# Group 0 in two halves over two queues, weights in pieces, and a new order of GpSimd's work

### What does this kernel compute?

```python
e = stack([tbl_f[ids[:, f]] for f in range(39)], axis=1)     # 512 x 39 x 16
def cin(X0, Xi, W, b):                                       # W: 128 x (39 * fields of Xi)
    return einsum('hjk,bjd,bkd->bhd', W.reshape(H, 39, -1), X0, Xi) + b[None, :, None]
x1 = cin(e, e, W0, b0); x2 = cin(e, x1, W1, b1); x3 = cin(e, x2, W2, b2)
z = concatenate([x.sum(axis=2) for x in (x1, x2, x3)], axis=1)
h = concatenate([z, dense_ctx], axis=1)
y = relu(relu(h @ W_top1 + b_top1) @ W_top2 + b_top2) @ W_top3
```

### What does the change do?

Group 0 is gathered, stored, loaded and multiplied in two halves of 16 samples (256 columns each), gathered as eighths of five fields; the stores and some of the loads are issued on ScalarE's queue. The weights `w1` come in ten pieces on ScalarE's queue, five before and five after the first half's rows. The second half's products move to GpSimd, its first layer into body 0. GpSimd gathers groups 0 and 1 ahead of the bodies (0 to 2 before); its order is new in all bodies, and bodies 1 and 2 have their own orders.

```diff
+HB = GB // 2
+HC = GC // 2
+EQ, EF = 8, 5
+ACT_EIGHTHS = (6, 4)
+ACT_FETCH = 4
 MIDDLE = dict(m=[1.4 + 4.6 * c for c in range(NCH)], x1=(29.6, 30.6), o=[21, 30, 40, 50], e=24.5,
-              n=[4.5, 14.5, 24.5, 34.5], g=[3 + 1.5 * i for i in range(QF)], p=[20 + 2.2 * c for c in range(NCH)],
-              q=[], r=[12.5, 22.5, 32.5, 42.5], kinds=KINDS)
-FIRST = dict(MIDDLE, m=[9 + 3.2 * c for c in range(NCH)], q=[0.1 * c for c in range(NCH)],
-             g=[13, 15, 17, 19, 23, 25, 27, 29, 33, 34], p=[35 + 0.5 * c for c in range(NCH)])
+              n=[4.5, 14.5, 24.5, 34.5], g=[(13 + i, 5 + i, 2) for i in range(5)] + [(23 + i, i, 3) for i in range(5)],
+              p=[(3 + c, 2 + c, 1) for c in range(5)] + [(34 + c, c, 2) for c in range(2)],
+              r=[12.5, 22.5, 32.5, 42.5], kinds=KINDS, h=None)
+FIRST = dict(MIDDLE, m=[25.5 + 1.45 * c for c in range(NCH)], x1=(35, 36),
+             h=dict(e=5, e_act=5.7, p=[1 + 0.5 * c for c in range(NCH)], m=[6.5 + c for c in range(NCH)],
+                    x1=(13.3, 14.2)),
+             g=[(13 + i, i, 2) for i in range(5)] + [(33 + i, 5 + i, 2) for i in range(5)],
+             p=[(23 + c, c, 1) for c in range(NCH)])
+SECOND = dict(MIDDLE, m=[15.5 + 2.2 * c for c in range(NCH)], ...
+THIRD = dict(MIDDLE, m=[7.4 + 3.6 * c for c in range(NCH)], ...
...
         def _(sp):
+            sp.dma_start(ids_h_sb[:, :, :].rearrange("p h i -> p (h i)"), ids_h).then_inc(s_ids_h, 16)
+            sp.dma_start(first_h_sb[:, :], first_h).then_inc(s_ids_h, 16)
...
-            sp.dma_start(w0a_raw, w0a).then_inc(s_w0, 16)
-            sp.dma_start(w0b_raw, w0b).then_inc(s_w0, 16)
-            sp.dma_start(w1_raw, w1).then_inc(s_w1, 16)
+            def fetch_half(h):
+                cols = slice(h * HC, (h + 1) * HC)
+                sp.dma_start(emb_t[0:NF, 0, cols], ...
+                sp.dma_start(xa[0:PP, 0, cols], half_pairs(h, 19, 0)).then_inc(s_ab_h[h][0], 16)
+                for c in range(NCH if h else ACT_FETCH):
+                    sp.dma_start(xb[0:PP, 0, c, cols], half_pairs(h, XBASE[c], 1)).then_inc(s_ab_h[h][c], 16)
-            sp.wait_ge(s_rows[0], 16 * QF)
-            spread(0, 0)
-            sp.wait_ge(s_zero, 1)
-            sp.wait_ge(s_xt, 96)
-            fetch(0, 0)
+            for h in range(2):
+                sp.wait_ge(s_rows_h[h], 16 * EF)
+                spread_eighths(sp, h, range(ACT_EIGHTHS[h]), 19)
+                sp.wait_ge(s_zero, 1)
+                sp.wait_ge(s_xt_h[h], 12 * 16)
+                fetch_half(h)
             sp.wait_ge(s_rows[1], 16 * QF)
             spread(1, 1)
-            sp.wait_ge(s_xt, 2 * 96)
-            fetch(1, 1)
             sp.wait_ge(s_embs, 1)
             diagonal(0, 0)
+            sp.wait_ge(s_xt, 96)
+            fetch(1, 1)
...
         def _(pe):
-            pe.wait_ge(s_w1hi, 6)
+            pe.wait_ge(s_w1hi, 2)
...
-            transposes(0, 0, y[YB - 1])
+            transposes_half(0)
             for c in range(NCH):
-                first_layer(0, 0, c)
-            pe.wait_ge(s_embs, 1)
+                first_layer_half(0, c)
...
         def _(act):
-            act.wait_ge(s_w1, 16)
-            for k in range(NS):
-                c = slice(k * 512, k * 512 + len(fields_of(k)) * H)
-                nc.scalar.copy(w_hi[:, c], w1_raw[:, c]).then_inc(s_w1hi, 1)
-            fields_out(0, 0, y[YB - 1])
-            x1_out(0, 0)
+            act.wait_ge(s_ids_h, 32)
+            act.dma_start(w0a_raw, w0a).then_inc(s_w0, 16)
+            act.dma_start(w0b_raw, w0b).then_inc(s_w0, 16)
+            weights(0, 5)
...
+            high_parts(0, 2)
+            spread_rest(0)
+            high_parts(2, 5)
+            act.wait_ge(s_xt_h[0], 12 * 16)
+            for c in range(ACT_FETCH, NCH):
+                act.dma_start(xb[0:PP, 0, c, 0:HC], half_pairs(0, XBASE[c], 1)).then_inc(s_ab_h[0][c], 16)
+            weights(5, NS)
+            spread_rest(1)
+            fields_half(0)
+            x1_half(0)
+            high_parts(5, NS)
...
         def _(dve):
+            low_parts(0, 5)
             for c in range(NCH):
-                dve.wait_ge(s_ab[0][c], 32 if c == 0 else 16)
-                product(nc.vector, 0, c).then_inc(s_prod_first, 1)
-            x1_low(0, 0)
+                dve.wait_ge(s_ab_h[0][c], 32 if c == 0 else 16)
+                product_half(nc.vector, 0, c).then_inc(s_prod_h[0], 1)
+            low_parts(5, 6)
+            x1_low_half(0)
+            low_parts(6, NS)
...
         def _(pool):
+                    elif kind == "I":
+                        pool.wait_ge(s_ab_h[1][i], 32 if i == 0 else 16)
+                        product_half(nc.gpsimd, 1, i).then_inc(s_prod_h[1], 1)
...
             pool.wait_ge(s_ids, 32)
-            for g in range(3):
-                for i in range(QF):
-                    gather(g, g % 2, i)
+            for i in range(QF):
+                gather(1, 1, i)
```

More of the change, by code:

```diff
@@ L83, in pe_order @@
     steps += [(m, ("M", c, 0)) for c, m in enumerate(at["m"])]
+    if at["h"]:
+        steps += [(at["h"]["e"], ("H", 0, 0))] + [(m, ("I", c, 0)) for c, m in enumerate(at["h"]["m"])]
     return steps + [(s, ("O", t, 0)) for t, s in enumerate(at["o"])]
@@ L90, in act_order @@
     steps += [(at["e"] + 0.5, ("E", 0, 0)), (at["x1"][0], ("X", 0, 0))]
+    if at["h"]:
+        steps += [(at["h"]["e_act"], ("H", 0, 0)), (at["h"]["x1"][0], ("J", 0, 0))]
     return steps + [(s + O_ACT, ("O", t, 0)) for t, s in enumerate(at["o"])]
 def pool_order(at):
-    return [(x, (kind.upper(), i, 0)) for kind in "gpqr" for i, x in enumerate(at[kind])]
+    steps = [(x, ("G", i, ahead)) for x, i, ahead in at["g"]] + [(x, ("P", c, ahead)) for x, c, ahead in at["p"]]
+    if at["h"]:
+        steps += [(x, ("I", c, 0)) for c, x in enumerate(at["h"]["p"])]
+    return steps + [(x, ("R", t, 0)) for t, x in enumerate(at["r"])]
 def in_bodies(order):
@@ L107, in sort @@
         return [(mine, what) for x, mine, what in sorted(steps)]
-    return {"first": sort(own(FIRST) + late(MIDDLE)), "middle": sort(own(MIDDLE) + late(MIDDLE)),
+    return {"first": sort(own(FIRST) + late(MIDDLE)), "second": sort(own(SECOND) + late(MIDDLE)),
+            "third": sort(own(THIRD) + late(MIDDLE)), "middle": sort(own(MIDDLE) + late(MIDDLE)),
             "last": sort([(x, True, what) for x, what in order(LAST)] + late(MIDDLE))}
@@ L123, with order_of @@
 POOL_ORDER = in_bodies(pool_order)
+ORDER_OF = {0: "first", 1: "second", 2: "third", NG - 1: "last"}
+def order_of(g):
+    return ORDER_OF.get(g, "middle") if isinstance(g, int) else "middle"
 BANKED = {kind: [(what, own) for own, what in steps if what[0] in "LOEN"]
@@ L153, in tile_chain @@
 def tile_chain(g, t):
-    own = [what for mine, what in CHAIN[body_of(g)] if mine and what[0] != "X" and what[1] == t]
-    after = [what for mine, what in CHAIN["middle"] if not mine and what[0] != "X" and what[1] == t]
+    own = [what for mine, what in CHAIN[body_of(g)] if mine and what[0] in "DV" and what[1] == t]
+    after = [what for mine, what in CHAIN["middle"] if not mine and what[0] in "DV" and what[1] == t]
     return own if body_of(g) == "last" else own + after
@@ L186, in loads, with build @@
 def loads(g, par, each):
-    return count(g, each // 2, each if par == 0 else each // 2)
-def build(nc, table, ids, first_row, ident_in, w0a, w0b, w1, w2, b0, b1, b2,
+    return count(g, each // 2, 0 if par == 0 else each // 2)
+def build(nc, table, ids, first_row, ids_h, first_h, ident_in, w0a, w0b, w1, w2, b0, b1, b2,
           wt1, wt1c, bt1, wt2, bt2, wt3, ctx_t, xt, out):
@@ L228, in build @@
         idx = sb("idx", [P, 2, QF], I32)
+        ids_h_sb = sb("ids_h_sb", [P, 2, EF], I32)
+        first_h_sb = sb("first_h_sb", [P, EF], I32)
+        idx_h = sb("idx_h", [P, 2, EF], I32)
         ident = sb("ident", [P, P])
@@ L239, in build @@
         s_const = sem("s_const")
+        s_b1r = sem("s_b1r")
         s_w0 = sem("s_w0")
-        s_w1 = sem("s_w1")
+        s_w1 = [sem(f"s_w1_{k}") for k in range(NS)]
         s_w1hi = sem("s_w1hi")
@@ L246, in build @@
         s_zero = sem("s_zero")
+        s_ids_h = sem("s_ids_h")
+        s_idx_h = sem("s_idx_h")
+        s_rows_h = [sem("s_rows_h0"), sem("s_rows_h1")]
+        s_xt_h = [sem("s_xt_h0"), sem("s_xt_h1")]
+        s_ab_h = [[sem(f"s_ab_h{h}_{c}") for c in range(NCH)] for h in range(2)]
+        s_embt_h = [sem("s_embt_h0"), sem("s_embt_h1")]
+        s_unit_h = sem("s_unit_h")
+        s_embs_h = sem("s_embs_h")
+        s_l0_h = sem("s_l0_h")
+        s_x1hi_h = sem("s_x1hi_h")
+        s_prod_h = [sem("s_prod_h0"), sem("s_prod_h1")]
+        s_x1_h = sem("s_x1_h")
         s_w0sum = sem("s_w0sum")
@@ L320, in bank, with spread_eighths, half_pairs, half_rows @@
             return y[bank_number(g, what, own)]
+        def spread_eighths(eng, h, eighths, base):
+            for i, q in enumerate(eighths):
+                n = EF if base or q < EQ - 1 else EF - 1
```

(232 more changed lines are left out.)

34 lines of the change are left out of this document (30 added, 4 removed).

### Where does the old version spend its time?

One profiled execution on the slowest core, in us unless ns is written; L12 is line 12 of the kernel. 1 busy time (PEld: TensorE's weight loads), 2 busy tenths in 40 slices (PEclk: granted clock), 3 DMA queues, 4 the chain that ended last, 5 costly groups with the idle time before them and its releaser, 6 DMA issues.

```text
span 664.1 us, 11748 instructions
## 1 busy us (share of the span) xinstructions
PE 633.3 (95%) x2502; PEld 457.1 (69%) x2502; DVE 547.1 (82%) x1357; ACT 483.7 (73%) x1695; POOL 404.6 (61%) x490
## 2 busy tenths in 40 slices
PE   0589999999999999999999999999999999999998
PEld 0257767777777777777777777777777777766563
DVE  2468888988898989898989889888989898888741
ACT  0347868787878778787878787877778787986742
POOL 5778877776858494858576776858492531122420
PEclk9999999999999999999999999999999999999999
DMA  7464242314140404031221314140404000600000
GB/s 214 110 168 103 59 117 46 93 15 125 14 124 9 127 7 128 7 100 36 66 71 42 95 18 119 14 123 9 129 7 130 2 5 0 239 5 1 0 1 0
DMA packets 66834, 44.52 MB, mean 67 GB/s; under 512 B 47457, under 2 KB 50401, under 8 KB 66546
## 3 DMA queue, kind: packets, MB, share of 16 engines
q1 hardware_dynamic: 61682, 42.85, 22.3%
q0 software_dynamic: 5120, 1.32, 2.9%
HBM read 40.89 MB, written 1.94 MB: 64 GB/s over the span
## 4 chain that ended last, share of the span: by engine, by line
PE 84%; POOL 7%; DVE 3%; issue 3%; DMA 2%; SPq 1%; ACT 0%; DVEq 0%; POOLq 0%
PE y L482 20%; PE y L483 19%; PE y L484 19%; PE ps_x L469 12%; PE y L490 5%; POOL rows L789 4%; POOL xb L684 2%; PE y L558 2%; PE y L537 2%; DVE acc L718 2%; DVE acc L727 1%; PE y L579 1%; PE y L569 1%; PE y L567 1%; PE y L568 1%
## 5 line engine op out<-in xcount | busy, mean ns | idle before, releaser
L625 ACT ACTIVATE y<-y,embs 128x128 f32<-128x128 f32 x1286 | 351.7, 354 | 69.8 <-PE y L484 68.2
L482 PE MATMUL y<-w_hi,x_hi 128*128 128x512 f32 (+1 forms) x640 | 301.6, 471 | 2.7 <-issue 1.6
L718 DVE SCALAR_TENSOR_TENSOR acc<-y,embs,acc 128x128 f32<-128x128 f32 x954 | 270.2, 345 | 15.8 <-PE y L484 0.5
L727 DVE TENSOR_TENSOR acc<-y,acc 128x512 f32<-128x512 f32 x322 | 222.0, 690 | 48.2 <-ACT y L625 32.8
L483 PE MATMUL y<-w_lo,x_hi 128*128 128x512 f32 (+1 forms) x640 | 247.6, 387 | 0.0
L484 PE MATMUL y<-w_hi,x_lo 128*128 128x512 f32 (+1 forms) x640 | 246.5, 385 | 0.0
L789 POOL DMA_INDIRECT rows<-in_table,idx x160 | 153.6, 960 | 55.7 <-issue 40.4
L482 PEld LDWEIGHTS y<-w_hi,x_hi 128*128 128x128 f32 x640 | 120.2, 188 | 56.0 <-issue 11.8
L483 PEld LDWEIGHTS y<-w_lo,x_hi 128*128 128x128 f32 x640 | 120.5, 188 | 44.0 <-issue 21.9
L803 POOL TENSOR_TENSOR halves<-acc 128x256 f32<-128x256 f32 x64 | 47.2, 737 | 148.8 <-DVE acc L718 135.8
L484 PEld LDWEIGHTS y<-w_hi,x_lo 128*128 128x128 f32 x640 | 120.2, 188 | 24.0
(11 more groups left out here) (59 smaller groups left out, 219.9 us busy)
## 6 DMA issues: line engine op xcount, KB each, us to landing
xb<-xt SPq DMA_DIRECT2D x112, 234.0 KB
xa<-xt SPq DMA_DIRECT2D x16, 234.0 KB
rows<-in_table,idx POOLq DMA_INDIRECT x160, 2.5
outer<-in_w SPq DMA_DIRECT2D x1, 2496.0 KB, 13.4
xb<-in_w SPq DMA_DIRECT2D x1, 2496.0 KB, 10.5
embd<-embs SPq DMA_DIRECT2D x128, 10.0 KB
xt<-rows SPq DMA_DIRECT2D x80, 20.0 KB, 1.6
emb_t<-xt SPq DMA_DIRECT2D x16, 78.0 KB
```

The costliest lines, as they stand in the source:

```text
L482: nc.tensor.matmul(o[:, 0:n], hi, w_hi[:, c], start=True, stop=False)
L625: last = nc.scalar.mul(to[:, c], ps[:, c], embs[:, par, t, f:f + 1])
L718: nc.vector.scalar_tensor_tensor(out=a[:, c], in0=ps[:, c], scalar=embs[:, par, t, f:f + 1], in1=a[:, c], op0=ALU.mult, op1=ALU.add).then_ ...
L727: nc.vector.tensor_tensor(a[:, 0:n], ps[:, 0:n], a[:, 0:n], ALU.add).then_inc(s_chain, 1)
```

### What were the times without the change?

| | |
|---|---|
| median of 3 runs | 666.6 us (666.16 to 669.62) |
| profiled execution, its own time | 666.01 us |
| its span in the trace | 664.1 us |
| TensorE matmul busy | 633.3 us, 95% |
| VectorE busy | 547.1 us, 82% |
| ScalarE busy | 483.7 us, 73% |
| GpSimd busy | 404.6 us, 61% |
| granted TensorE clock | full in all 40 slices |
| chain that ended last | PE 84%, POOL 7%, DVE 3%, issue 3%, DMA 2% |

### Did it help?

New time over old: 1.0167, so slower.

The changed kernel took 678.41 us (median of 4 runs, 677.53 to 680.35), the kernel before 667.21 us in the same comparison: a ratio of 1.0167, 95% interval 1.013 to 1.0203. It is 11.2 us slower. The profiled execution took 680.35 us, with a span of 678.5 us and a mean granted clock of 0.98; the other runs show 0.985 to 0.987.

The account below looks back on a forecast made before the run. TensorE was taken to set the end. A first weighted product 12 us earlier, less 2 us of first layer, 1 to 2 of bank waits and 0 to 2 of GpSimd waiting, gave net 8 us: 658.5 us, range 653.5 to 664.

Parts of the forecast that it names:

- the change acts only at the start and just behind it: TensorE is busy all 160 us from 180 to 340 us, so gain only at the start, loss only by gaps after.
- GpSimd's part costs 0 to 2 us: GpSimd's second-half and group 1 products come after 15 gathers, near 29.99 us as before: 0 to 2 us of waiting.
- The sentence on how it could end slower: Rows of groups 1 and 2 reach TensorE a few microseconds late in each of three bodies: 670 us; slower 0.07.
- the forecast's sum: First weighted product 12 us earlier, less first-layer time, bank waits and GpSimd waiting given back: net 8 us.
- the first weighted product starts 12 us earlier, at 28.5: Group 0's first product with the field weights moves from 40.28 to about 28.5 us, 12 us earlier.
- The term of the gathers: At group 0's start, five of ten gathers leave the serial path: 6.2 us gained.
- The half's fewer bytes: Group 0's first half loads half the bytes: about 3 us of the 6.9 gained.
- The term of the weights: Group 0's rows wait behind half the weights only: 2 to 3 us gained, an estimate.
- casts still to do cost 1 to 2 us of bank waits in the first body: ScalarE and VectorE start the body with casts still to do: 1 to 2 us of bank waits given back.
- the second half gives back 2 us: Second half's first layer lies inside TensorE's full stretch: seven matmuls of about half of 592 ns, 2 us with transposes.

Follow-up runs that it names:

- the three costs mended: The changed kernel with GpSimd's order moved earlier, weight pieces 5 to 9 held back and unread matmuls filling TensorE's gaps ahead of slot 0: 668.39 us, ratio 1.0001.

### Why was the prediction wrong?

The prediction was 658.5 us, with 0.78 for faster; measured were 678.41, 1.0167 times the kernel before. The main cause is GpSimd's new order of gathers and products in the first bodies: with that order alone moved earlier, and everything else of the change kept, the kernel took 671.4 us, 7.0 less; and with the order put into the old kernel, without halves, it took 675.6 us, 7.6 more than the old kernel in the same runs (there the new positions of the first layer came with it). The order is not the whole miss: 671.4 us is still 13 over the forecast, because the start brought 4.8 us instead of 12, and that was spent again in the first bodies.

**That the change acts only at the start and just behind it** held. From body 4 to body 15 (a body is the run of one group's 40 slots) the changed kernel runs 12.7 us behind without moving, with TensorE busy 159.96 us of 160.

**That GpSimd's part costs 0 to 2 us** is the step that failed most. The forecast looked only at when group 1's rows leave GpSimd, which was near enough (its last gather began at 31.21 us, before at 29.99), and took the rest of the new order as harmless. TensorE waited 5.2 us on GpSimd's products, in three places, by two mechanisms. GpSimd works through its steps in order, and a tile's sum that waits for VectorE blocks the products placed behind it: at 57 us it stood 1.7 us at such a sum, and TensorE waited 1.55 us for group 1's first product. And with one group fewer gathered ahead, rows came late: the gathers of group 4 ended at 144 us, with 13 us of stores and loads still to come before the first product, so TensorE waited 2.55 us. For group 3 it waited 1.07 us; a sum and late loads both stand ahead of that product, and which of them held it was not separated. The sentence on how it could end slower, that the rows of groups 1 and 2 come late in three bodies, for 670 us with a chance of 0.07, named one of the two mechanisms and the number of bodies, but not the groups: group 1's rows were in time, and group 2's first layer waited for no product.

**The clock** has no term in the forecast's sum, so that a gap was to cost its own length. After two of the waits the granted clock fell to 0.5, its 1.2 GHz level: its mean is 0.58 from 62 to 66 us and 0.52 from 158 to 164. With the gaps, those of the start too, filled by matmuls whose results nothing reads, it was 1.00 in both stretches and from 30 to 38 us, and the kernel took 675.7 us: the low clock cost about 2.7 us. It makes the loss larger, but the old kernel with the new order was 7.3 us behind at body 4 with the clock full up to there.

**That the first weighted product starts 12 us earlier, at 28.5**, came to 4.8, at 35.45. The term of the gathers was right: the first portion's last gather ends at 10.5 us instead of 17.5, a gain of 6.9 where 6.2 were summed. The term of the weights, a gain of 2 to 3 us, failed: the rows' first store followed 4.0 us after that gather, before 2.9. The half's fewer bytes, summed at 3 us, gave 1.5 us from the first store to the first product, and 0.4 of that was lost again up to the last product: VectorE's products of half the columns took 6.7 us from first to last, those of all columns before 6.3, each waiting on its loads. Five pieces of `w1` that went out on ScalarE's queue beside these loads were in their way: held back until the loads had landed they left the products 3.2 us and the start 2.3 us earlier. The Trainium skill says in "DMA: Bandwidth & Descriptors", section "Issuing engines are not separate DMA queues", that DMAs of all issuing engines run on the same 16 DMA engines and interleave; the trace agrees, with four of the seven loads issued on SyncE's queue and the DMA engines 96% busy from 24 to 30 us. Another 2.0 us were lost between the last product and the first weighted product, which lie 5.0 us apart instead of 3.1: TensorE's clock was at 0.5 from 26 us on, and on VectorE the sixth weight piece's low part (34.31 us) stood ahead of the first half's low part (34.91).

**That casts still to do cost 1 to 2 us of bank waits in the first body** did not show: beside its wait for group 1's product TensorE stood still for 0.2 us in all there.

**That the second half gives back 2 us** was too small. Its seven matmuls with what they add to the next slot take 0.44 us each (43.61 to 43.86 us, and 0.42 instead of 0.23 for the matmul behind it), 3.1 us, which now lie in body 0. With GpSimd's order moved earlier, the weights held back and the start's gaps filled, slot 0, the first weighted product, came 8.5 us earlier than in the kernel before, and the kernel took 668.39 us against 668.32: body 0 had become 5.9 us longer, and most of the rest went by body 4. So the start's gain, where it was real, was paid back in the first bodies. Of the 2.8 us beyond the second half's matmuls in body 0, 1.65 are TensorE's wait for a copy by ScalarE ahead of that half's first layer; what pays the last 1.1 us was not taken apart.

### What carries over to other kernels?

When an engine that feeds the bottleneck works in order, a new order has to be judged by the blocking steps ahead of each product, not by its busy share: GpSimd was 60% busy, and its order still cost 7 us. Here a start 8.5 us earlier was used up by body 4: bringing a start forward pays only as far as the later handoffs also move forward. Follow the second, third and fourth group through as well as the first. A second queue did not take the weight pieces out of the way of the loads; issuing them later did, and the products took 3.2 us instead of 6.7.

### What did the runs show of the hardware?

The clock's fall did not follow from a gap's length alone. In the changed kernel an idle stretch of 1.55 us at 60 us was followed by a fall; in the old kernel with the new order one of 1.93 us at the same place was not, nor was one of 1.53 us, up to 59.60 us, in the changed kernel with five weight pieces held back:

```profile
60.00:66.00 6.00, 6.00 (x22) 3.74 (x21) 3.95 (x12) 2.23 (x8) 6.00 (x6) 1.00 0.08 12
```

And near the end it fell with TensorE busy throughout, in the changed kernel:

```profile
626.00:630.00 4.00, 4.00 (x10) 1.39 (x9) 0.01 (x1) 1.39 (x4) 1.59 (x4) 0.90 0.00 0
630.00:634.00 4.00, 4.00 (x7) 1.69 (x7) 4.00 (x5) 4.00 (x10) 2.73 (x4) 0.67 0.01 2
```

All five experiments' traces have such a fall there too: 0.58 from 624 to 628 us in the old kernel with the new order, 0.50 from 621 to 624 with GpSimd's order moved earlier, 0.51 from 615 to 622 with the three costs mended, and likewise in the other two. The profiled execution of the kernel before has none, but 27 of its 28 executions beside the experiments show a mean clock of 0.992 to 0.997. So the change need not be its cause. What ends the full clock at that place stays open.
